# A two-layer sandwich kernel: root chain and gates ahead of attention tiles 2 and 3, and the last head but one with attention times values as fp32 products

### What is the reference?

```python
H, DK, DV = 16, 64, 128                       # tokens: (2, 1024, 512)
qg, kv = _split_heads(tokens @ Wqg), _split_heads(tokens @ Wkv)
queries, gates = qg[..., :DK], qg[..., DK:]
keys, values = kv[..., :DK], kv[..., DK:]
queries, keys, values = l2norm(queries), l2norm(keys), l2norm(values)
sim = einsum('bhid,bhjd->bhij', queries, keys)
r = 1.0 / (exp(ls_iaw) + 1.0)[None, :, None, None]
attn = square(relu(1.0 - r * (1.0 - sim)))
aggr = einsum('bhij,bhjd->bhid', attn, values)
out = tanh_norm(aggr) * tanh(silu(gates)) * exp(ls_hws)   # then @ Wo
```

### What was edited?

VectorE does the root chain of a turn before attention tile 2 instead of after it, and the gates before tile 3 instead of after it. ScalarE takes both back squares ahead of relu 2, and the tanh of the norm ahead of relu 4. Head 14 (`WHOLE`) is treated like the last one: relu alone on ScalarE, one VectorE instruction per tile, values copied whole, fp32 products. Its new buffers lie over those of `v` and `a_hi`. The special order of turn 14 on TensorE is removed, so that the common order holds.

```diff
-    LAST = H0 - 1
+    LAST, WHOLE = H0 - 1, H0 - 2
+    v_whole = Region(mem.nc, mem.base, mem.tag, v_at).sb("v_whole", [P, NT, DV])
+    whole = Region(mem.nc, mem.base, mem.tag, a_at)
+    a_whole = [whole.sb(f"a_whole{i}", [P, N]) for i in range(2)]
...
+            elif n == WHOLE:
+                if j in (0, HALF):
+                    pe.wait_ge(s_vhi, 2 * n + j // HALF + 1)
+                for c in range(2):
+                    cols = slice(c * 512, (c + 1) * 512)
+                    mm = pe.matmul(agg_t[:, cols], v_whole[:, j, :], a_whole[j % 2][:, cols], start=(j == 0), stop=(j == NT - 1))
...
-            if m and not l:
-                similar(n, 6)
-                aggregate(n, 4)
-                similar(n, 7)
-                aggregate(n, 5)
-                aggregate(n, 6)
-                turn_queries(n + 1, 1)
-                similar(n + 1, 0)
-                turn_keys(n + 1, 1)
-                aggregate(n, 7)
-                similar(n + 1, 1)
-                return
...
-            if n and t in (0, HALF):
+            if 0 < n < LAST and t in (0, HALF):
                 act.wait_ge(s_vlo, 2 * (n - 1) + t // HALF + 1)
+            if n == LAST and t in (0, HALF):
+                act.wait_ge(s_vhi, 2 * (n - 1) + t // HALF + 1)
...
         def square(n, j):
-            if n == LAST:
+            if n >= WHOLE:
                 return
...
             if b:
                 back_squares(n - 1, 0)
+                back_squares(n - 1, 1)
             relu(n, 2)
-            if b:
-                back_squares(n - 1, 1)
             square(n, 2)
...
             relu(n, 3)
             square(n, 3)
+            if b:
+                norm_tanh(n - 1)
...
             if m:
                 queries_hi(n + 1, 0)
-            if b:
-                norm_tanh(n - 1)
             square(n, 4)
...
         def values_lo(n, h):
-            if n == LAST:
+            if n >= WHOLE:
                 return
...
-            if n == LAST:
+            if n >= WHOLE:
+                x, y = (aff_last, attn_last) if n == LAST else (aff, a_whole)
                 dve.wait_ge(s_relu, NT * n + j + 1)
                 dve.wait_ge(s_core, NT * n + j - 1)
-                dve.scalar_tensor_tensor(out=attn_last[j % 2][:], in0=aff_last[j % 2][:], scalar=by, in1=aff_last[j % 2][:],
+                dve.scalar_tensor_tensor(out=y[j % 2][:], in0=x[j % 2][:], scalar=by, in1=x[j % 2][:],
                                          op0=ALU.mult, op1=ALU.mult).then_inc(s_attn, 1)
...
             half_sums(n + 1, 0)
-            attention(n, 2)
             if b:
                 back_sums(n - 1)
                 roots(0, 4 * HALF + NT)
...
             half_norms(n + 1, 0)
+            attention(n, 2)
 
             queries(n + 1, 0)
             values_lo(n + 1, 0)
             keys_lo(n + 1, 0)
-            attention(n, 3)
-
-            queries_lo(n + 1, 0)
             if b:
                 gates(n - 1)
+            queries_lo(n + 1, 0)
+            attention(n, 3)
+
             attention(n, 4)
```

More of the change, by code:

```diff
@@ L590, in layer0_heads @@
     W3 = 2 * HW
-    LAST = H0 - 1
+    LAST, WHOLE = H0 - 1, H0 - 2
     w_raw = mem.sb("w_raw", [P, KD, W3])
     w = [mem.sb(f"w{i}", [P, KD, W3], F32R) for i in range(2)]
+    v_at = mem.at
     v = [[mem.sb(f"v{e}{i}", [P, NT, DV], F32R) for i in range(2)] for e in range(2)]
@@ L605, in layer0_heads @@
     aff = [mem.sb(f"aff{i}", [P, N]) for i in range(2)]
+    a_at = mem.at
     a_hi = [mem.sb(f"a_hi{i}", [P, N], F32R) for i in range(2)]
@@ L875, in values_hi @@
             tiles = slice(h * HALF, (h + 1) * HALF)
-            act.activation(v[n % 2][0][:, tiles, :], qkvg[:, tiles, SV:SG], ACT.Copy).then_inc(s_vhi, 1)
+            act.activation((v_whole if n == WHOLE else v[n % 2][0])[:, tiles, :], qkvg[:, tiles, SV:SG], ACT.Copy).then_inc(s_vhi, 1)
         def silu(n, h):
```

### What did one profiled run look like?

How to read it: one execution, slowest core, us unless ns; L and a number is a source line. 1 busy time by engine, 2 the same in 40 slices (tenths; PEclk the granted TensorE clock), 3 DMA queues, 4 the chain that set the end, 5 groups by cost and what they waited for, 6 DMA issues and landing times.

```text
span 1247.0 us, 16113 instructions; the slowest of 8 cores (1225.0 to 1247.0 us)
## 1 busy us (share of the span) xinstructions
PE 1152.1 (92%) x5886; PEld 944.0 (76%) x5886; DVE 881.9 (71%) x1856; ACT 712.4 (57%) x999; POOL 34.9 (3%) x86
## 2 busy tenths in 40 slices
PE   4899999999999999999997899999999988999796
PEld 4789989888898888888886477878887776432495
DVE  4567786788778877887777766776656864674445
ACT  3576776877787777777775723332223321667333
POOL 0000000000000000000000000000000014101000
PEclk9888888999999999999998999999999987999899
DMA  4100000000000101110002203234421121000232
GB/s 119 26 18 9 26 26 1 26 26 26 1 27 26 26 1 26 26 26 4 23 1 76 60 19 91 60 105 103 113 82 56 38 60 43 1 17 1 60 102 68
DMA packets 54270, 51.27 MB, mean 41 GB/s; under 512 B 11952, under 2 KB 41008, under 8 KB 54192
## 3 DMA queue, kind: packets, MB, share of 16 engines
q1 hardware_dynamic: 54192, 50.25, 15.0%
HBM read 47.62 MB, written 2.62 MB: 40 GB/s over the span
## 4 chain that ended last, share of the span: by engine, by line
PE 66%; DVE 22%; ACT 6%; issue 5%; DMA 1%; SPq 0%; DVEq 0%; ACTq 0%
PE heads_fill L680 15%; PE heads_sim L360 6%; PE heads_fill L1456 4%; PE heads_agg_ps L1456 4%; PE heads_fill L1915 4%; PE heads_sim L710 3%; PE heads_sim L711 3%; PE heads_agg_ps L729 3%; PE heads_agg_ps L730 3%; PE heads_agg_ps L731 3%; DVE heads_a_lo L1172 3%; DVE heads_a_hi L1171 2%; PE heads_agg_ps L1938 2%; PE heads_fill L844 1%; PE heads_sim L1947 1%
## 5 line engine op out<-in xcount | busy, mean ns | idle before, releaser
L680 PE MATMUL heads_fill<-heads_w,xT_hi 128*128 128x384 f32 x1024 | 272.8, 348 | 1.0 <-DVE xT_lo L291 1.0
L680 PEld LDWEIGHTS heads_fill<-heads_w,xT_hi 128*128 128x128 f32 x1024 | 193.0, 197 | 9.1 <-DVE xT_lo L291 1.2
L680 PE MATMUL heads_fill<-heads_w,xT_lo 128*128 128x384 f32 x512 | 176.8, 345 | 0.0
L909 ACT ACTIVATE heads_aff<-heads_sim,scal,heads_rn 128x1024 f32<-128x1024 f32 x120 | 144.7, 1206 | 33.6 <-PE heads_sim L711 33.4
L1172 DVE SCALAR_TENSOR_TENSOR heads_a_lo<-heads_aff,heads_rn,heads_a_hi 128x1024 fp32r<-128x1024 f32 x120 | 154.1, 1284 | 4.3
L1171 DVE TENSOR_SCALAR heads_a_hi<-heads_aff,heads_rn 128x1024 fp32r<-128x1024 f32 x120 | 90.0, 750 | 92.2 <-ACT heads_aff L915 72.7
L858 ACT ACTIVATE heads_qkvg<-heads_fill 128x384 f32<-128x384 f32 x128 | 62.6, 489 | 114.0 <-PE heads_fill L680 113.8
L915 ACT ACTIVATE heads_aff<-heads_aff 128x1024 f32<-128x1024 f32 x120 | 126.7, 1056 | 1.0
L710 PE MATMUL heads_sim<-heads_q,heads_k_hl 128*128 128x512 f32 x256 | 109.6, 428 | 1.4 <-DVE heads_q L1142 1.4
L729 PE MATMUL heads_agg_ps<-heads_a_hi,heads_v 128*128 128x512 f32 x240 | 101.2, 422 | 6.1 <-DVE heads_a_lo L1172 6.1
L711 PE MATMUL heads_sim<-heads_q,heads_k_hl 128*128 128x512 f32 x256 | 103.2, 403 | 0.0
(11 more groups left out here) (268 smaller groups left out, 2118.4 us busy)
## 6 DMA issues: line engine op xcount, KB each, us to landing
heads_w_raw<-in_Wkv SPq DMA_DIRECT2D x15, 384.0 KB, 4.9
gu_raw_gu<-in_gu_words SPq DMA_DIRECT2D x11, 512.0 KB, 5.4
out_wo_raw<-in_Wo SPq DMA_DIRECT2D x16, 256.0 KB, 5.6
heads_w_raw<-in_Wqg SPq DMA_DIRECT2D x15, 256.0 KB, 4.1
gu_sc_gu<-in_gu_scales SPq DMA_DIRECT2D x11, 256.0 KB, 5.5
gu_raw_down<-in_down_words SPq DMA_DIRECT2D x11, 256.0 KB, 3.3
layer_raw_w<-in_gate SPq DMA_DIRECT2D x11, 256.0 KB, 3.2
layer_raw_w<-in_up SPq DMA_DIRECT2D x11, 256.0 KB, 4.4
```

The costliest lines, as they stand in the source:

```text
L680: mm = pe.matmul(out, xT[i][:, k, t * P:(t + 1) * P], w[j][:, k, :], start=(k == 0 and (i, j) == PAIRS[0]), stop=(k == KD - 1 and (i, j) = ...
L909: act.activation(out[:], sim_ps[j % 2][:], ACT.Relu, bias=scal[:, 2, n:n + 1], scale=rn[n % 2][:, j, 1:2]).then_inc(s_relu, 1)
```

### How fast was the old version?

| what | value |
|---|---|
| median of 3 runs | 1242.19 us (1239.75 to 1242.44) |
| the profiled execution | 1248.99 us |
| its span on the slowest core (core 6) | 1247.0 us, mean granted clock 0.949 |
| spans of all cores | 1225.0 to 1247.0 us |
| PE busy over the span | 1152.1 us (92%) |
| DVE busy over the span | 881.9 us (71%) |
| ACT busy over the span | 712.4 us (57%) |

### What was predicted before the run?

In the sixteen heads TensorE was taken as the limit, busy except for two short stalls. 16 us from the stalls plus 9 us from turn 14 made 25 us, to 1217 us, range 1208 to 1229.

### Did it help?

Change in run time: -2.7%.

The changed kernel took 1217.63 us (median of 4 runs, 1207.26 to 1265.01) against 1242.32 us before (4 runs, 1239.75 to 1243.33). The ratio is 0.973 with a 95% interval of 0.9708 to 0.9753, which is 33.5 us (0.027 of 1242.3). In some runs, two of these four among them, one die had a lower granted clock than the other; the medians contain them, the ratios do not, and where no ratio is given the text names the times of the runs that are left. The profiled execution took 1207.26 us, its span 1205.3 us on core 7.

A forecast was written before the change was run, and what follows sets the result against it.

The forecast's parts named there:

- The places in the queue: VectorE: gates end near 622, some 2 us before TensorE asks; attention tiles 2 and 3 about 2 and 0.8 us later.
- the strongest way to a slower kernel: Later tiles 2 and 3 hold up their aggregates by 2 us in each of 13 turns: near 1250 us; slower 0.04.
- the clock fall under the denser stream: The granted clock falls more often under the denser stream, the commoner way to lose part of the gain; no size given.
- the count of turns: Stalls counted ten times between 100 and 650 us; nothing won in the first two turns, at reduced clock with TensorE busy.
- TensorE's two stalls in each turn: TensorE's waits for gates (12.6 us) and scaled queries (3.6 us) both go: 16 us.
- Turn 14: Turn 14 falls from 43 us to about 33 us by fewer instructions and earlier query transposes: 10 us.
- double counting: 1 of the 10 us in turn 14 could be counted twice, leaving 9.
- about as long as the six products that they replace: Head 14's fp32 products on TensorE, four records in 1.88 us, take about as long as the six they replace.

### Why the change was worth 29 to 33 us, and where the forecast of 25 us fell short

The change moved three things: VectorE's root chain (the small operations for the reciprocal roots) ahead of attention tile 2, the gates ahead of tile 3, and head 14 to fp32 products in the common order. The kernel became faster by 33.5 us in the first comparison (ratio 0.973) and by 29.0 us when it was repeated (ratio 0.9766). The median of the first four runs, 1217.63 us, meets the forecast of 1217 us by luck: those runs spread from 1207.26 to 1265.01 us, and the ratio stands for 33.5 us where 25 were forecast.

**Main cause.** Each of the 13 turns 1 to 13 went from 40.81 to 39.20 us, 20.9 us in all, because VectorE's root chain now fills time in which VectorE had waited for ScalarE (3.11 us ahead of tile 2 in turn 13). In the kernel before, VectorE works without a pause from there to the low weights of the next projection, so an earlier start makes everything in that run early. With the gates moved alone, and the chain behind tile 2, a turn still took 40.60 us: TensorE no longer waited for the gates but 0.6 us each for the scaled queries and for the low weights. With the chain moved alone a turn took 39.61 us. With both it took 39.20 us, and in that state TensorE is busy throughout (431.8 of 432 us in the repeated run). The Trainium skill, "PSUM — Partial Sum Buffer", section "Engine vs sequencer instructions", says that VectorE's queue is strictly first in, first out; the trace agrees, since with the gates moved alone the item at the end of the run (the low weights, which ended at 576.72) waited behind all that stood ahead of it, from 559.59 on.

**The places in the queue.** The forecast said that the gates would be ready about 2 us before TensorE asks, and that tiles 2 and 3 would end 2 us and 0.8 us later without harm. In turn 13 the gates ended 1.8 us ahead of their transposes (590.10 and 591.92), and in turn 12 as well (550.88 and 552.71). Relative to the start of turn 13, tile 2 began 2.05 us later (6.75 instead of 4.70) and tile 3 0.78 us later (13.69 instead of 12.91), and no aggregate in turns 1 to 13 waited. So the strongest way to a slower kernel, late tiles that hold up their aggregates, did not come about. Nor did the clock fall under the denser stream: from 220 to 614 us it was 1.00 on all eight cores in the first profiled execution of the changed kernel.

**The step that failed: the count of turns.** The forecast took 16 us for TensorE's two stalls in each turn, for the gates and for the scaled queries, from ten turns of the slowest core, and said that the first turns "ran at a reduced granted clock with TensorE always busy, so nothing is won there". The term measured 20.9 us, as all thirteen turns gained. The reduced clock belonged to that execution and to four of its cores (2, 3, 6 and 7). Here are cores 0 and 6 of the kernel before, 60 to 220 us (length, busy us of PE, PEld, DVE, ACT and POOL, granted clock, DMA share, GB/s):

```profile
60.00:220.00 160.00, 153.03 (x812) 135.95 (x812) 126.70 (x229) 122.64 (x158) 0.00 (x0) 1.00 0.07 21
...
60.00:220.00 160.00, 159.17 (x751) 143.91 (x750) 117.42 (x208) 114.19 (x146) 0.00 (x0) 0.81 0.06 16
```

Core 0 ran that stretch at 1.00 and had the stalls there too: from 100 to 640 us it waited 13 times for the gates and 13 times for the queries.

```profile
PE heads_fill L844 <- DVE heads_sq L1179: 16.4, 13, 1.3
PE heads_fill L689 <- DVE heads_q_two L1136: 4.8, 13, 0.4
```

That is 21.2 us, and it could have been read before the change was run. The reduced clock may also be why the first comparison came out larger than the second: the kernel before spanned 1225.0 to 1232.8 us on the four cores at a clock of 0.975 or more and 1241.7 to 1247.0 us on the four others, and the slowest core counts. On core 1, with a mean clock of 0.985 in both profiled executions, the span went from 1225.0 to 1198.1 us, 26.9 us. These spans fit that reading; whether the other runs of the kernel before in that comparison had the same clock is not known.

**Turn 14.** The forecast had 10 us there, less 1 us for double counting: 43.1 to 33 us. It went to 34.9 us in the repeated run and to 34.9 to 36.5 us on the cores of the first profiled execution, the longer ones at a mean clock of 0.94 to 0.95; with turn 15, on the cores compared here, 74.9 to 66.7 us, 8.2 us (7.5 to 9.0 us by the core of the kernel before). The direction and most of the size were right. The forecast took the fp32 products to be about as long as the six products that they replace, by the 1.88 us of their records, and that was wrong. By the chain of waits one tile takes 1.72 us on TensorE, while six fp32r products take 1.39 us from the first start to the next instruction (605.72 to 607.11 in the trace of before); 8 tiles make 2.6 us, an estimate. The chain of the changed kernel, start and duration in us:

```profile
618.08 1.72 PE heads_agg_ps L733 x4
```

Whether this price is what kept turn 14 about 2 us above the forecast is not shown: the forecast did not add up its 33 us from steps, and TensorE still waits 2.9 to 3.3 us in the turn. One half of a tile is thus 0.86 us against about 0.23 us for one fp32r product of the same shape, a ratio of 3.7. The Trainium skill, "FP8 and Floating Point Precision", section "TensorE Precision Notes", gives true fp32 four passes through the array; the rows agree with that as far as they go.

The forecast named both parts of the gain in turn 14, fewer operations on VectorE and the query transposes ahead of aggregate 6, without weighing them. With turn 14's old order on TensorE put back, turns 14 and 15 took 69.5 us; with head 14 split into high and low parts again, 69.1 us; with both put back, 73.4 us; with the whole change, 66.7 us. Each part gives about 4 us alone, and together they give 6.7 us; the remaining 1.5 us of the 8.2 came with the new order of VectorE and ScalarE (74.9 to 73.4 us). The two parts overlap because both shorten the wait for VectorE near the end of the turn: 4.96 us with neither, 1.98 or 2.97 us with one, 0.4 to 0.8 us with both. The common order also cuts the last wait, for ScalarE, from 2.7 to 1.1 us.

The forecast left out what the clock did there. Behind the long wait the kernel before ran at a granted clock of 0.50, on its slowest core from 678 to 688 us; with head 14 split again the clock fell as well, and with both changes it stayed at 1.00 through turn 14 on all cores of the repeated run. Here are the slowest core of the kernel before and the slowest core of that run (the first stretch is ten us, the second all of turn 14):

```profile
678.00:688.00 10.00, 6.68 (x19) 5.11 (x20) 4.46 (x5) 1.38 (x2) 0.00 (x0) 0.50 0.00 0
...
618.40:653.28 34.88, 31.56 (x134) 21.31 (x132) 23.96 (x49) 19.21 (x26) 0.00 (x0) 1.00 0.20 69
```

What such a stretch costs can be read where one kernel ran both ways: with fp32 products and the old order, one core at 0.50 behind the wait took 40.18 us for turn 14 and another, with the same waits at 1.00, took 37.69 us. So the 4 us of each part hold a share of the clock that was not separated.

**What stays open.** Why four cores had the reduced clock in the first profiled execution was not settled. When only the gates or only the root chain was moved, the earlier squares and tanh on ScalarE stayed in place; their own share was not tried. With the gates alone VectorE still idled 3.31 us ahead of tile 2, so the new order on ScalarE did not shorten that idle time by itself.

### What carries over to other kernels?

When an engine works a long fixed queue without a pause, moving one awaited item forward may only move the wait to the items behind it, as it did here (40.82 to 40.60 us a turn); look for the idle time in front of the run and move into it whatever is ready then (39.61 us). When a stall is counted on the slowest core, compare it with a core at full clock, since a clock spell there can hide stalls that other cores have (16.2 us counted here against 21.2). When a long wait is removed, look at the granted clock behind it too: part of the gain may lie there.

### What did the runs show of the hardware?

In the first profiled execution of the kernel before, four of eight cores had a granted clock of 0.81 to 0.82 from 60 to 220 us, between the two levels of 1.2 and 2.4 GHz, although TensorE was busy for 159 of the 160 us on them; then it rose to 1.00. On core 6 turns 1 and 2 took 44.3 us each in it, against 40.8 us later. The denser stream of the changed kernel did not lower the clock in turns 3 to 13 of its profiled execution: TensorE was busy for 39.19 of 39.20 us of turn 13 there, at a granted clock of 1.00.

The same wait did not always bring the clock down. With fp32 products and the old order of turn 14, TensorE waited 2.0 us ahead of aggregate 6 on cores 0 and 7 of one execution; behind it the granted clock was 0.50, the level of 1.2 GHz, on core 0 and 1.00 on core 7 (645 to 650 us).
